# Masked tiles of the row maxima go two by two through TensorE: both products, then both masks

## The chip, the core and the metric

The kernel runs on one core of a Trainium2 chip. Its time is the device time of one execution in microseconds (us). TensorE is called PE here, its weight loads PEld, VectorE DVE, ScalarE ACT, GpSimd POOL, and SyncE, which only issues transfers, SP.

## What is computed

One transformer block on x of shape (2, 1024, 128): a modulated layer norm, latent causal attention with 16 heads, a residual, a second modulated norm, a routed feed-forward part, a residual. What matters for the change is the attention:

```
q, k, v = heads(x @ c_attn_w.T + b)                    # 16 heads of 8
q_lat, k_lat = rope(q @ q2l.T + b), rope(k @ kv2l.T + b)   # 32 latents
att = (q_lat @ wqk.T + b) @ k_lat.T / sqrt(32)         # 1024 x 1024 for each head
att = softmax(where(causal, att, -inf))
y   = att @ (v @ kv2l.T + b)
```

The softmax needs the largest score of each row. The kernel computes the scores twice: once with queries on the partitions, only to take each row's maximum, and once transposed, with that maximum already in two extra rows of the operands, for the exponentials.

## The kernel before

**Units.** Four heads of one batch make a unit: 8 units, called t = 0 to 7. A unit has NC = 12 steps, called c = 0 to 11, one for each chunk of 128 keys: steps 0 to 7 for the later half of the queries, 8 to 11 for the earlier half. In a step PE computes the transposed scores of the chunk for two pairs of heads (`scores`, L1247, two products each), ACT takes the exponentials of each pair (L493), POOL zeroes the upper triangle of a diagonal chunk (L741), and two steps later (LAG = 2) PE multiplies them with the values (`values`, L1261). The output bank O is summed over the steps of a half. ACT copies it to `oc` (L523) in step 10 for the half that ended in step 7, and in step 2 for the one that ended in step 11, and the first `values` of the next half waits for that copy. These are the `values` of chunk 8 in step 10, called V8 below, and of chunk 0 in step 2, called V0.

**Row maxima.** Between these, the unit after the present one (t + 1) gets its maxima. Its scores are cut into 38 tiles, numbered 0 to 37 (`MAXES`), each filling at most one PSUM bank of 512 columns: PE computes the product (L1222, fp32r, one matmul for each head in the tile) and DVE reduces the tile to one column (L878). A tile that reaches the diagonal gets a mask on top: a bf16 matmul (L1226) of the 128x128 identity with `maskb` adds a large negative number to what lies above the diagonal. Masked are tiles 0 to 10 and 27 to 37. Tiles 0 and 27 hold four heads (mask of 512 columns), 1, 2, 28 and 29 two (256 columns), the other masked ones one (128 columns). The tile of a row is told by its columns. Tiles are written P (product) and M (mask) with their number below, the two scores products of a step S0 and S1.

**Who also works for the unit after.** In steps 0 to 5 PE projects queries and keys of unit t + 2 (`project`, L1202, and `map_q`, L1208), ACT evicts them (L470), POOL rotates them (L661, L664) and splits the keys (L669), SP writes the pieces to a buffer in DRAM (`operands<-parts`), and SP and ACT load them from there into `stack` (`stack<-operands`, waited for by the tiles' products). The keys' load is issued once both halves were written to it.

**What sets the order.** `plan()` writes, for each of the 96 steps, a list that PE, ACT and DVE all walk: the step's tiles are dealt out in four shares, ahead of S0, ahead of S1, ahead of the values and ahead of the end, and between them stand S0, the projection, S1, the values. Products of tiles, projections and the transposes of the maxima (`turn`, L1235) and outputs (`norm`, L1270) take three PSUM banks (4, 5, 7) in rotation, in this order (`BANK`): whoever comes fourth waits in `bank_free` until the first was read. The first 31 tiles of unit 0 stand ahead of all steps (`PRE`) and go one by one; its last seven are in steps 0 to 2 of unit 0, and all 38 of unit 1 in steps 3 to 11.

Of the kernel before, what the change touches and what calls it, by code (L numbers as in the profile page):

```python
# [36 lines left out]
SR = 3 * L  # L37
# [6 lines left out]
HALVES = [1, 0]  # L44
# [3 lines left out]
NC = len(CHUNKS)  # L48
# [4 lines left out]
def max_width(i, part):  # L53

    return min(512, 128 * (i + 1) - 512 * part)
# [3 lines left out]
MAXES = [(ph, i, part, j, max(1, min(G, 512 // max_width(i, part))))  # L59
         for ph, q in enumerate(HALVES) for part in range(q, -1, -1) for i in range(4 * q, 4 * q + 4)  # L60
         for j in range(0, G, max(1, min(G, 512 // max_width(i, part))))]
# [47 lines left out]
COPY_STEP = [(LAST[ph] + LAG + 1) % NC for ph in range(2)]  # L109


def plan():

    def act_cost(g):
        t, c = divmod(g, NC)
        return (G * CHUNKS[c][4] + STEP_COST + COPY_COST * (c in COPY_STEP) + HIGH_COST * (c in KH_STEP and t + 2 < NU) +
                JOB_COST * sum((g, p) in JOBS for p in range(2)) + sum(LATE_COST + SQRT_COST * (x == ("z", 0)) for x in LATE.get((t, c), ())))

    maxes, turns = {}, {}
    for v, (first, last) in MAX_AT.items():  # L120
        items = list(range(NM_PRE if v == 0 else 0, NM))
        cost = [max_width(i, part) * n + MAX_COST for _, i, part, _, n in MAXES]
        act = [act_cost(g) for g in range(first, last + 1)]
        at, total = 0, sum(cost[m] for m in items)
        for g in range(first, last + 1):
            while items and (g == last or at + cost[items[0]] / 2 < total * sum(act[:g - first + 1]) / sum(act)):
                m = items.pop(0)
                at += cost[m]
                maxes.setdefault(g, []).append(("max", m, v))
                if m + 1 in NM_END:  # L130
                    turns.setdefault(g + 1, []).append(("turn", NM_END.index(m + 1), v))
    steps = []
    for g in range(NC * NU):
        t, c = divmod(g, NC)
        mine, order = list(maxes.get(g, ())), []
        norm = [("norm", 1, t - 1)] if c == 3 and t else [("norm", 0, t)] if c == NC - 1 else []
        for left, rest in ((4, [("scores", 0, t)]), (3, [JOBS.get((g, 0))] + [("scores", 1, t)]),
                           (2, turns.get(g, []) + [("values", 0, t)]), (1, [JOBS.get((g, 1))] + norm)):
            share = -(-len(mine) // left)
            order += mine[:share] + [x for x in rest if x]  # L140
            mine = mine[share:]
        steps.append(order)
    return steps


STEPS = plan()
# [17 lines left out]
def adaln_block(nc, d, out):  # L164
    with ExitStack() as ctx:
        def sb(name, shape, dt=F32):
            return ctx.enter_context(nc.sbuf_tensor(name, shape, dt))

        def sem(name):
            return ctx.enter_context(nc.semaphore(name))  # L170
# [14 lines left out]
        identb = sb("identb", [128, 128], BF16)  # L185
        maskb = sb("maskb", [128, 128], BF16)
# [36 lines left out]
        with ExitStack() as shared:  # L223
            stack = [shared.enter_context(nc.sbuf_tensor(f"stack{p}", [128, 2, 2, G, 512], F32R))
                     for p in range(2)]
        late, _ = sb("late", [128, 2 * G * T]), sb("late2", [128, 2 * G * T])
# [48 lines left out]
        def rope_tile(u, a, half, rot):  # L275
# [26 lines left out]
        keys_in, queries_in = ([sem(f"{name}{h}") for h in range(2)] for name in ("keys_in", "queries_in"))  # L302
# [4 lines left out]
        max_mm, max_done, nm_step, nm_done, nm_tr, nmT_done = (sem(n) for n in (  # L307
            "max_mm", "max_done", "nm_step", "nm_done", "nm_tr", "nmT_done"))
# [779 lines left out]
        def _(pe):  # L1088
            mm = nc.tensor.matmul
# [53 lines left out]
            def bank_free(kind, n, u, bank=None):  # L1143

                bank = BANK[kind, n, u] if bank is None else bank
                content_read(bank)
                last[bank] = (kind, n, u)
                return ps[:, bank, :]
# [50 lines left out]
            def project(u, n):  # L1199
                a, half, rot = PROJ[n]  # L1200
                pe.wait_ge(*((first_s8[half], (a if half else 1 - a) + 1) if u == 0 else (s8_in, 48 * u)))
                mm(bank_free("proj", n, u), wsplit[:, 2 * a + rot, :],  # L1202
                   s8[:, a, 512 * half:512 * half + 512], start=True, stop=True).then_inc(proj_mm, 1)
# [4 lines left out]
                mm(bank_free("wqk", ph, u), wqk, rope_tile(u, 0, half, 0),  # L1208
                   start=True, stop=True).then_inc(wqk_mm, 1)

            def max_scores(v, m):

                ph, i, part, j0, heads = MAXES[m]
                w = max_width(i, part)
                st = stack[v % 2]
                k0 = 512 * part
                diagonal = k0 + w == 128 * (i + 1)
                pe.wait_ge(keys_in[part], 16 * (v + 1))
                pe.wait_ge(queries_in[HALVES[ph]], 16 * (v + 1))
                bank = bank_free("max", m, v)[:, 0:heads * w].rearrange("p (j n) -> p j n", n=w)  # L1220
                for j in range(heads):
                    ins = mm(bank[:, j, :], st[0:SR, 0, i // 4, j0 + j, 128 * (i % 4):128 * (i % 4) + 128],  # L1222
                             st[0:SR, 1, part, j0 + j, 0:w],
                             start=(j == 0), stop=not diagonal, skip_group_check=True)
                if diagonal:
                    ins = mm(bank[:, :, w - 128:w], identb[:],  # L1226
                             maskb[:].rearrange("p (o n) -> p o n", o=1).to_broadcast([128, heads, 128]),
                             start=False, stop=True, skip_group_check=True)
                ins.then_inc(max_mm, 1)

            def turn(v, ph):

# [6 lines left out]
            def scores(t, c, pair):  # L1239

                _, q, k, off, w = CHUNKS[c]
                st = stack[t % 2]
                if NC * t + c >= 1:
                    pe.wait_ge(exp_done, 2 * NC * t + 2 * (c - 1) + pair + 1)
                for n in range(2):
                    j = 2 * pair + n
                    ins = mm(E[pair][:, n, 0:w], st[0:SR + 2, 1, k // 4, j, 128 * (k % 4):128 * (k % 4) + 128],  # L1247
                             st[0:SR + 2, 0, q, j, off:512], start=True, stop=True)
                ins.then_inc(score_mm, 1)

            def values(t, c):

                ph, q, k, off, w = CHUNKS[c]
                if c in DIAG:
                    pe.wait_ge(sel_done, len(DIAG) * t + DIAG.index(c) + 1)
                else:
                    pe.wait_ge(exp_done, 2 * NC * t + 2 * c + 2)
                if k == 0 and 2 * t + ph > 0:
                    pe.wait_ge(o_done, 2 * t + ph)
                for j in range(G):  # L1260
                    ins = mm(O[32 * j:32 * j + 32, off:512], vu[t % 2][:, k, j, :], probs[:, c % RING, j, 0:w],  # L1261
                             start=(k == 0), stop=(c in LAST), skip_group_check=True)
                ins.then_inc(pv_mm, 1)
# [127 lines left out]
            for t in range(NU):  # L1391
                if t < 2:
                    pe.wait_ge(key_ones, t + 1)
                for c in range(NC):
                    if c in (0, LAST[0] + 1):
                        pe.wait_ge(row_in[HALVES[CHUNKS[c][0]]], 16 * (t + 1))
                    if c == 0:
                        pe.wait_ge(vu_done, t + 1)
                    for kind, n, u in STEPS[NC * t + c]:
                        if kind == "scores":  # L1400
                            scores(t, c, n)
                        elif kind == "values" and c >= LAG:
                            values(t, c - LAG)
                        elif kind == "values" and t >= 1:
                            values(t - 1, NC + c - LAG)
                        elif kind == "max":
                            max_scores(u, n)
                        elif kind == "proj":
                            project(u, n)
                        elif kind == "wqk":  # L1410
                            map_q(u, n)
                        elif kind == "turn":
                            turn(u, n)
                        elif kind == "norm":
                            norm(u, n)
                    for kind, k in LATE.get((t, c), ()):
                        late(kind, k)
# [74 lines left out]
```

## Time and profile before

| what | value |
|---|---|
| median of 3 runs | 460.26 us (458.04 to 465.66) |
| profiled execution | 462.33 us, span 460.5 us |
| PE busy | 406.8 us (88%) |
| DVE, ACT, POOL busy | 303.9, 262.7, 190.2 us |
| mean granted PE clock | 0.939 |

The span is what the profile covers, the profiled execution's time has 1.8 us around it. The execution profiled lies 2.1 us over the median of the three runs. Matmul ends are modelled in the profile, so the distance between the starts of two matmuls is read, not their durations. A bracket behind a row gives the idle time ahead of it on its engine and who ended it.

### The profile page before, as it was taken

How to read it: one execution, taken by the hardware profiler on the slowest of the kernel's cores; microseconds unless marked ns; L12 is line 12 of the kernel's file. 1: busy time of each engine (PE TensorE's matmuls, PEld its weight loads, DVE VectorE, ACT ScalarE, POOL GpSimd, SP SyncE). 2: the span in 40 equal slices, each digit the busy share in tenths (PEclk: the TensorE clock that was granted, in tenths of full speed). 3: DMA queues.
4: the chain of work that ended last, by engine and by line, in shares of the span. 5: the costliest groups of instructions: out<-in, count | busy, mean ns of one | idle time of the engine just before them, and what ended most of it. 6: DMA issues, size and time to landing. Idle time of an engine off the chain costs nothing.

```text
span 460.5 us, 7175 instructions
## 1 busy us (share of the span) xinstructions
PE 406.8 (88%) x2394; PEld 233.4 (51%) x2394; DVE 303.9 (66%) x662; ACT 262.7 (57%) x394; POOL 190.2 (41%) x195
## 2 busy tenths in 40 slices
PE   3696887999999999998998999999889979898795
PEld 2243433554554555555455555455455543384475
DVE  6789576478857857875885777587477913514493
ACT  3254632666566667667666765866534765834450
POOL 3300256854464677469373745637101270111000
PEclk9799695599999999999999999999999998998997
DMA  8179885975851793486279249534900000001001
GB/s 268 58 239 328 218 288 163 277 203 143 270 140 69 224 284 113 138 261 154 94 224 275 96 138 283 132 130 147 273 3 1 3 2 2 0 1 47 0 1 46
DMA packets 26802, 66.06 MB, mean 143 GB/s; under 512 B 2256, under 2 KB 7152, under 8 KB 23568
## 3 DMA queue, kind: packets, MB, share of 16 engines
q1 hardware_dynamic: 24144, 54.41, 38.8%
q10 hardware_dynamic: 2624, 11.21, 9.4%
q8 instruction: 20, 0.33, 0.3%
q14 instruction: 14, 0.11, 0.1%
HBM read 34.94 MB, written 30.41 MB: 142 GB/s over the span
## 4 chain that ended last, share of the span: by engine, by line
PE 59%; DVE 12%; DMA 10%; ACT 7%; issue 5%; POOL 4%; ACTq 1%; SPq 0%; DVEq 0%
PE ps L1222 16%; PE ps L1261 12%; PE ps L1247 12%; DMA stack<-operands 5%; PE ps L1208 4%; DMA operands<-parts 3%; PE ps L1337 3%; DVE pm L878 3%; PE ps L1202 3%; PE ps L1226 3%; DMA extra<-in_vmap 2%; ACT probs L493 2%; POOL rope L661 2%; PE ps L1277 1%; ACT rope L470 1%
## 5 line engine op out<-in xcount | busy, mean ns | idle before, releaser
L878 DVE TENSOR_REDUCE pm<-ps 128x1 f32<-128x512 f32 (+3 forms) x304 | 190.1, 658 | 78.7 <-PE ps L1226 60.0
L493 ACT ACTIVATE probs<-ps 128x1024 f32<-128x1024 f32 (+1 forms) x192 | 151.3, 810 | 95.8 <-PE ps L1247 95.0
L1222 PE MATMUL ps<-stack 96*128 96x512 f32 (+3 forms) x384 | 138.1, 406 | 13.7 <-DMA stack<-operands 4.0
L1247 PE MATMUL ps<-stack 98*128 98x512 f32 (+3 forms) x384 | 115.2, 390 | 1.6 <-ACT probs L493 1.4
L1222 PEld LDWEIGHTS ps<-stack 96*128 96x128 f32 x384 | 70.5, 198 | 79.7 <-issue 69.9
L661 POOL TENSOR_TENSOR rope<-rope,tables 128x512 f32<-128x512 f32 x56 | 71.0, 1277 | 77.0 <-ACT rope L470 76.7
L741 POOL TENSOR_SCALAR_AFFINE_SELECT probs<-probs 128x512 f32<-128x512 f32 x64 | 41.3, 646 | 141.3 <-ACT probs L493 141.3
L1261 PE MATMUL ps<-probs,vu 128*32 128x512 f32 (+3 forms) x768 | 83.9, 509 | 5.4 <-ACT oc L523 5.4
L1247 PEld LDWEIGHTS ps<-stack 98*128 98x128 f32 x384 | 67.4, 198 | 18.2 <-issue 9.4
L470 ACT ACTIVATE rope<-ps,consts 128x512 f32<-128x512 f32 x56 | 38.3, 685 | 19.5 <-PE ps L1202 14.8
L1226 PE MATMUL ps<-maskb,identb 128*128 128x128 bf16 (+2 forms) x176 | 47.1, 267 | 0.0
L664 POOL TENSOR_TENSOR rope<-rope 128x512 f32<-128x512 f32 x28 | 35.7, 1275 | 2.2
L1202 PE MATMUL ps<-s,wsplit 96*128 96x512 f32 x64 | 31.5, 509 | 2.6 <-DVE s L839 1.5
L1226 PEld LDWEIGHTS ps<-maskb,identb 128*128 128x128 bf16 x176 | 18.0, 102 | 25.9 <-issue 20.6
L1261 PEld LDWEIGHTS ps<-probs,vu 128*32 128x32 f32 x768 | 15.5, 108 | 23.8 <-issue 14.6
L870 DVE SCALAR_TENSOR_TENSOR parts<-ps,bqk,parts 128x512 fp32r<-128x512 f32 x16 | 12.0, 751 | 12.0 <-ACT parts L478 11.8
L478 ACT ACTIVATE parts<-ps,bqk 128x512 fp32r<-128x512 f32 x16 | 11.0, 687 | 15.7 <-PE ps L1208 15.3
L1208 PE MATMUL ps<-rope,weights 128*128 128x512 f32 x30 | 18.8, 711 | 1.2 <-DVE rope L1014 0.9
L1202 PEld LDWEIGHTS ps<-s,wsplit 96*128 96x128 f32 x64 | 13.5, 216 | 10.8 <-issue 5.5
L669 POOL TENSOR_TENSOR parts<-rope,parts 128x512 fp32r<-128x512 f32 x14 | 17.9, 1279 | 1.6 <-ACT parts L485 1.6
L913 DVE RECIPROCAL recd<-ps 128x16 f32<-128x16 f32 x16 | 4.1, 254 | 21.3 <-PE ps L1270 21.3
L1337 PEld LDWEIGHTS ps<-w2g,parts 128*128 128x128 f32 x128 | 16.3, 209 | 1.7 <-issue 1.7
(159 smaller groups left out, 370.5 us busy)
## 6 DMA issues: line engine op xcount, KB each, us to landing
operands<-parts SPq DMA_DIRECT2D x32, 512.0 KB, 3.0
stack<-operands SPq DMA_DIRECT2D x20, 768.0 KB, 7.6
stack<-operands ACTq DMA_DIRECT2D x12, 768.0 KB, 7.7
operands<-parts SPq DMA_DIRECT2D x32, 256.0 KB, 3.4
s<-q_scratch SPq DMA_DIRECT2D x21, 256.0 KB, 4.5
q_scratch<-stack SPq DMA_DIRECT2D x4, 1024.0 KB, 9.0
xs<-in_x SPq DMA_DIRECT2D x4, 256.0 KB, 6.8
tables<-in_tables SPq DMA_DIRECT2D x1, 1024.0 KB, 7.2
```

Of the source, the lines that this page charges most:

```text
L470: nc.scalar.activation(rope_tile(u, a, half, rot), ps[:, BANK["proj", n, u], :], ACT.Identity, bias=bias).then_inc(proj_ev, 1)
L493: nc.scalar.activation(probs[:, c % RING, 2 * pair:2 * pair + 2, 0:w], E[pair][:, :, 0:w], ACT.Exp).then_inc(exp_done, 1)
L661: nc.gpsimd.tensor_tensor(r, r, table[:, 512 * half:512 * half + 512], ALU.mult).then_inc(rope_step, 1)
L664: nc.gpsimd.tensor_tensor(plain, plain, rotated, ALU.add).then_inc(rope_done, 1)
L741: nc.gpsimd.affine_select(out=p, in_=p, compare_op=ALU.is_ge, fill=0.0, base=0, pattern=[[0, G], [1, 128]], channel_multiplier=-1).then_in ...
L878: nc.vector.tensor_reduce(pm[v % 2][:, i // 4, i % 4, j:j + heads, part], ps[:, BANK["max", m, v], 0:heads * w].rearrange("p (j n) -> p j ...
L1202: mm(bank_free("proj", n, u), wsplit[:, 2 * a + rot, :], s8[:, a, 512 * half:512 * half + 512], start=True, stop=True).then_inc(proj_mm, 1)
L1208: mm(bank_free("wqk", ph, u), wqk, rope_tile(u, 0, half, 0), start=True, stop=True).then_inc(wqk_mm, 1)
L1222: ins = mm(bank[:, j, :], st[0:SR, 0, i // 4, j0 + j, 128 * (i % 4):128 * (i % 4) + 128], st[0:SR, 1, part, j0 + j, 0:w], start=(j == 0), ...
L1226: ins = mm(bank[:, :, w - 128:w], identb[:], maskb[:].rearrange("p (o n) -> p o n", o=1).to_broadcast([128, heads, 128]), start=False, sto ...
L1247: ins = mm(E[pair][:, n, 0:w], st[0:SR + 2, 1, k // 4, j, 128 * (k % 4):128 * (k % 4) + 128], st[0:SR + 2, 0, q, j, off:512], start=True, ...
L1261: ins = mm(O[32 * j:32 * j + 32, off:512], vu[t % 2][:, k, j, :], probs[:, c % RING, j, 0:w], start=(k == 0), stop=(c in LAST), skip_group ...
```

## The change

`masked(m)` tells whether tile m has a mask. `plan()` now puts two masked tiles that follow each other in a step into one group and deals out groups, not tiles, so that a share may hold an even number more. `paired()` turns the two tiles into one entry for PE: `max_scores` computes both products and then both masks. Each tile's semaphore is still raised by its mask. ACT, DVE and the table of banks walk the same steps, in the new order of tiles. The tiles ahead of the units are not paired.

```diff
+def masked(m):
+    _, i, part, _, _ = MAXES[m]
+    return 512 * part + max_width(i, part) == 128 * (i + 1)
...
+        groups = []
+        for x in mine:
+            if groups and len(groups[-1]) == 1 and masked(groups[-1][0][1]) and masked(x[1]):
+                groups[-1].append(x)
+            else:
+                groups.append([x])
         for left, rest in ((4, [("scores", 0, t)]), (3, [JOBS.get((g, 0))] + [("scores", 1, t)]),
                            (2, turns.get(g, []) + [("values", 0, t)]), (1, [JOBS.get((g, 1))] + norm)):
-            share = -(-len(mine) // left)
-            order += mine[:share] + [x for x in rest if x]
-            mine = mine[share:]
+            share = -(-len(groups) // left)
+            order += [x for group in groups[:share] for x in group] + [x for x in rest if x]
+            groups = groups[share:]
...
+def paired(order):
+    work = []
+    for kind, n, u in order:
+        if work and kind == "max" and work[-1] == ("max", n - 1, u) and masked(n - 1) and masked(n):
+            work[-1] = ("pair", n - 1, u)
+        else:
+            work.append((kind, n, u))
+    return work
...
-            def max_scores(v, m):
...
-                if diagonal:
-                    ins = mm(bank[:, :, w - 128:w], identb[:],
-                             maskb[:].rearrange("p (o n) -> p o n", o=1).to_broadcast([128, heads, 128]),
-                             start=False, stop=True, skip_group_check=True)
-                ins.then_inc(max_mm, 1)
+            def max_scores(v, *tiles):
+                banks = {}
+                for m in tiles:
...
+                    banks[m] = bank_free("max", m, v)[:, 0:heads * w].rearrange("p (j n) -> p j n", n=w)
...
+                    if not masked(m):
+                        ins.then_inc(max_mm, 1)
+                for m in tiles:
+                    if masked(m):
+                        w, heads = max_width(MAXES[m][1], MAXES[m][2]), MAXES[m][4]
+                        mm(banks[m][:, :, w - 128:w], identb[:],
+                           maskb[:].rearrange("p (o n) -> p o n", o=1).to_broadcast([128, heads, 128]),
+                           start=False, stop=True, skip_group_check=True).then_inc(max_mm, 1)
...
-                    for kind, n, u in STEPS[NC * t + c]:
+                    for kind, n, u in paired(STEPS[NC * t + c]):
...
+                        elif kind == "pair":
+                            max_scores(u, n, n + 1)
```

PE around the end of step 1 of unit 1 (units 2 to 5 have the same order), before: P3 and M3, the values of chunk 11 of the unit before, P4 and M4, the projection, P5 and M5, P6 and M6.

```order
L1222 MATMUL ps<-stack 128x384
L1226 MATMUL ps<-maskb,identb 128x128
L1261 MATMUL ps<-probs,vu 32x128 x4
L1222 MATMUL ps<-stack 128x384
L1226 MATMUL ps<-maskb,identb 128x128
L1202 MATMUL ps<-s,wsplit 128x512
L1222 MATMUL ps<-stack 128x384
L1226 MATMUL ps<-maskb,identb 128x128
L1222 MATMUL ps<-stack 128x384
L1226 MATMUL ps<-maskb,identb 128x128
```

The same place now, from P4 on (products of tiles stand at L1246, masks at L1254, projections at L1226, values at L1288):

```order
L1246 MATMUL ps<-stack 128x384
L1254 MATMUL ps<-maskb,identb 128x128
L1288 MATMUL ps<-probs,vu 32x128 x4
L1226 MATMUL ps<-s,wsplit 128x512
L1246 MATMUL ps<-stack 128x384 x2
L1254 MATMUL ps<-maskb,identb 128x128 x2
```

P3 went ahead of this place, P4 stands ahead of the values and P6 ahead of M5.

PE from the values of chunk 7 in step 9 to V8 in step 10 of unit 1, before: V7, then P34, M34, S0, P35, M35, S1, P36, M36, V8.

```order
L1261 MATMUL ps<-probs,vu 32x128 x4
L1222 MATMUL ps<-stack 128x512
L1226 MATMUL ps<-maskb,identb 128x128
L1247 MATMUL ps<-stack 128x256 x2
L1222 MATMUL ps<-stack 128x512
L1226 MATMUL ps<-maskb,identb 128x128
L1247 MATMUL ps<-stack 128x256 x2
L1222 MATMUL ps<-stack 128x512
L1226 MATMUL ps<-maskb,identb 128x128
L1261 MATMUL ps<-probs,vu 32x512 x4
```

The same place now (scores at L1274):

```order
L1288 MATMUL ps<-probs,vu 32x128 x4
L1246 MATMUL ps<-stack 128x512 x2
L1254 MATMUL ps<-maskb,identb 128x128 x2
L1274 MATMUL ps<-stack 128x256 x2
L1246 MATMUL ps<-stack 128x512
L1254 MATMUL ps<-maskb,identb 128x128
L1274 MATMUL ps<-stack 128x256 x2
L1288 MATMUL ps<-probs,vu 32x512 x4
```

P35 and M35 moved from behind S0 to ahead of it, and P36 is now the only tile between S0 and V8. V7 now stands behind S1 of step 9, no longer behind a mask.

## Rows read from the trace of the kernel before

**Rows 1.** The page: PE's busy time, and its granted clock in 40 slices.
```profile
PE 406.8 (88%) x2394; PEld 233.4 (51%) x2394; DVE 303.9 (66%) x662; ACT 262.7 (57%) x394; POOL 190.2 (41%) x195
...
PEclk9799695599999999999999999999999998998997
```

**Rows 2.** The waits: engine, line, waited for: us in total, times, longest us.
```profile
PE ps L1261 <- ACT oc L523: 5.4, 9, 1.9
...
PE ps L1222 <- DMA stack<-operands: 4.0, 4, 1.4
```

**Rows 3.** PE's timeline, step 2 of unit 3: start, us, what, [idle before].
```profile
216.21 0.39 PE L1222 MATMUL ps<-stack 96*128 96x512 f32 x1
216.44 0.23 PE L1226 MATMUL ps<-maskb,identb 128*128 128x128 bf16 x1
216.48 0.48 PE L1222 MATMUL ps<-stack 96*128 96x512 f32 x1
216.81 0.23 PE L1226 MATMUL ps<-maskb,identb 128*128 128x128 bf16 x1
216.87 1.08 PE L1208 MATMUL ps<-rope,weights 128*128 128x512 f32 x2
```

**Rows 4.** PE's timeline, step 1 of unit 3: a two-head mask, a one-head tile.
```profile
212.60 0.28 PE L1226 MATMUL ps<-maskb,identb 128*128 128x256 bf16 x1
212.64 0.48 PE L1202 MATMUL ps<-s,wsplit 96*128 96x512 f32 x1
212.95 0.63 PE L1247 MATMUL ps<-stack 98*128 98x512 f32 x2
213.42 0.34 PE L1222 MATMUL ps<-stack 96*128 96x384 f32 x1
213.60 0.23 PE L1226 MATMUL ps<-maskb,identb 128*128 128x128 bf16 x1
213.77 0.43 PE L1261 MATMUL ps<-probs,vu 128*32 128x128 f32 x8
```

**Rows 5.** PE's timeline late in unit 7: bf16 matmuls of one column, weights new for each.
```profile
415.15 0.24 PE L1345 MATMUL ps<-onesb,rope 128*128 128x1 bf16 x4
415.25 0.24 PE L1345 MATMUL ps<-onesb,tables 128*128 128x1 bf16 x4
```

**Rows 6.** The timeline of PE and ACT, step 10 of unit 3, up to V8.
```profile
242.12 0.48 PE L1247 MATMUL ps<-stack 98*128 98x256 f32 x2
...
242.64 0.60 ACT L493 ACTIVATE probs<-ps 128x512 f32<-128x512 f32 x1 [0.17 <-PE ps L1247]
...
243.13 0.58 ACT L523 COPY oc<-ps 128x512 f32<-128x512 f32 x1
...
243.86 1.06 PE L1261 MATMUL ps<-probs,vu 128*32 128x512 f32 x8 [0.34 <-ACT oc L523]
```

**Rows 7.** The chain of waits, unit 3 into unit 4: start, us, what.
```profile
239.11 4.48 DMA operands<-parts
...
243.61 6.89 DMA stack<-operands
...
250.54 0.66 PE ps L1222 x4
```

**Rows 8.** PE's timeline, step 0 of unit 3: P0's four products.
```profile
210.80 0.66 PE L1222 MATMUL ps<-stack 96*128 96x128 f32 x4 [1.30 <-DMA stack<-operands]
```

**Rows 9.** The chain of waits, steps 0 and 1 of unit 5.
```profile
291.00 0.70 ACT rope L470
...
291.84 0.48 PE ps L1222 x2
...
294.21 0.57 DVE pm L878
...
294.92 0.41 PE ps L1222
```

**Rows 10.** DVE's timeline, step 2 of unit 3: two row maxima of 512 columns.
```profile
216.71 1.29 DVE L878 TENSOR_REDUCE pm<-ps 128x1 f32<-128x512 f32 x2 [0.25 <-PE ps L1226]
```

More of the change, by code:

```diff
@@ L1209, in map_q @@
                    start=True, stop=True).then_inc(wqk_mm, 1)
-            def max_scores(v, m):
[L1213 to L1224, printed above, removed]
-                if diagonal:
-                    ins = mm(bank[:, :, w - 128:w], identb[:],
-                             maskb[:].rearrange("p (o n) -> p o n", o=1).to_broadcast([128, heads, 128]),
-                             start=False, stop=True, skip_group_check=True)
-                ins.then_inc(max_mm, 1)
+            def max_scores(v, *tiles):
+                banks = {}
+                for m in tiles:
+                    ph, i, part, j0, heads = MAXES[m]
+                    w = max_width(i, part)
+                    st = stack[v % 2]
+                    pe.wait_ge(keys_in[part], 16 * (v + 1))
+                    pe.wait_ge(queries_in[HALVES[ph]], 16 * (v + 1))
+                    banks[m] = bank_free("max", m, v)[:, 0:heads * w].rearrange("p (j n) -> p j n", n=w)
+                    for j in range(heads):
+                        ins = mm(banks[m][:, j, :], st[0:SR, 0, i // 4, j0 + j, 128 * (i % 4):128 * (i % 4) + 128],
+                                 st[0:SR, 1, part, j0 + j, 0:w],
+                                 start=(j == 0), stop=not masked(m), skip_group_check=True)
+                    if not masked(m):
[6 more added lines that the diff above has]
+                           start=False, stop=True, skip_group_check=True).then_inc(max_mm, 1)
```

## The prediction

> **What bounds the kernel now.** I read the page first. PE is busy 88% of the span and its granted clock is at the full level, 2.4 GHz, for nearly all of units 1 to 6 [rows 1]; so the price of PE's work counts, but 88% is an average. The waits come next: PE stands still for little, and for two things above all, 5.4 us in nine places for the copy of the output bank by ACT, and 4.0 us in four places for `stack<-operands`, the load of a unit's keys [rows 2]. The timelines then show the units as a beat of about 39.8 us (units 3 and 4 have their P0 at 210.80 [rows 8] and 250.54 [rows 7]). Within a unit the path leaves PE twice.
>
> First, the chain into P0 [rows 7]: POOL splits the keys in step 6, the piece is written to DRAM from 239.11 for 4.48 us, the keys' load takes 6.89 us from 243.61, and P0 starts at 250.54. Whatever PE does in steps 8 to 11 has no part in that. Units 2, 3, 4 and 6 begin their tiles that way. These are the four waits of 4.0 us in all: 1.4 at the most, in unit 6, 1.3 in unit 3 [rows 8], which leaves 1.3 for units 2 and 4, of which I give unit 4 1.0.
>
> Second, V8 [rows 6]: it waits for the copy to `oc`, which ACT makes right behind the first exponential of step 10, which needs S0 of that step. S0 starts at 242.12, V8 at 243.86, 1.74 us later, and PE is idle 0.34 us ahead of it. So V8 hangs on when S0 comes, not on how much PE has to do after it.
>
> **What a mask costs.** A 512 column product behind scores runs 0.23 us until the next matmul starts (216.21 to 216.44); one behind a mask runs 0.33 (216.48 to 216.81); the mask itself takes 0.04 of starts [rows 3]. So a one-head mask costs 0.04 + 0.10 = 0.14 us (two tiles apart by 0.365 between their masks, less 0.23: 0.13). Its own columns account for 0.05, the difference of products of 512 and 384 columns, 0.23 and 0.18 [rows 3, 4]. The rest, 0.08, is the next fp32 weight load, which a short mask doesn't cover. A bf16 weight load is another matter: four one-column matmuls with new weights each take 0.10 us, 25 ns for load and all [rows 5]. So a second mask's load lies under the first mask, and a mask ahead of a mask costs 0.05 to 0.06 us: **0.07 us less for a pair** of one-head tiles. A two-head mask costs 0.04 + (0.31 - 0.23) = 0.12 with the projection behind it [rows 4, 3], but its 256 columns need 0.107 by themselves (twice 0.053): a pair that begins with it, or with a four-head mask, gains 0.01.
>
> The Trainium skill ("TensorE: Matmul & The Clock Gate", "Back-to-back issue gap") puts 128-column matmuls with loads at some 81 ns each in a sustained stream. By that a pair would gain 0.13 - 0.08 = 0.05 us and not 0.07; PE's sum below would be 40 x 0.02 = 0.8 us smaller, 2.2. No row here has two 128-column bf16 matmuls side by side.
>
> **How much that is.** Units 1 to 5 get eight pairs each, at 0, 2, 5, 7, 9, 28, 31 and 34, of which five begin with a one-head tile: 5 x 0.07 + 3 x 0.01 = 0.38 us. Unit 0 gets 13 pairs (ten such: 0.73), unit 6 nine (five: 0.39). Sum 5 x 0.38 + 0.73 + 0.39 = 3.0 us off PE, 0.65% of the time. The question is what of it reaches the end.
>
> **Steps 1 to 7.** In units 1, 2 and 5, P2 waits for the eviction of a projection by ACT (291.00 + 0.70, P2 at 291.84 [rows 9]), behind ACT's own exponentials: saving on pair 0 is lost there. From P2 on: pair 2 gains 0.01. M4 used to be followed by the projection and P5, and P6 waited for the bank that DVE frees by reducing tile 4: 294.21 + 0.57, P6 at 294.92 [rows 9], some 0.2 us of PE idle. Now the values of chunk 11 stand between M4 and P6. DVE has tiles 2, 3 and 4 in a row: M2 at about 292.25, its reduction 0.3 later, 0.63 + 0.56 + 0.56 for the three [rows 9, 10], so P6 can go at about 294.45. PE gets there about then, 0.45 before the old time. Ahead of the query map, step 2's pairs bind PE to DVE again: the map needs tile 6's bank, and DVE does tiles 5 and 6 from 294.9 to 296.0. So 0.3 of it are kept, and by pair 9 another 0.07 would come, which I leave as margin. **Gain 0.3 us by step 3**, then nothing changes until step 8.
>
> In units 3 and 4, P0 comes later within the unit, because of the keys, and DVE starts with tile 0 and then has no rest: five reductions (three of 0.63, two of 0.56 to 0.57) from about 212.0, as M0 now stands behind P1, end at 215.0, and P6 goes at 215.15, 0.2 early. Tiles 5 and 6 follow until 216.7, and the map, which needs tile 6's bank, goes at 216.85: it stood at 216.87 [rows 3]. **Gain 0.1 us** (pair 9 alone).
>
> **Steps 8 to 10.** Dealt out in pairs, one tile more stands ahead of S0 of step 10: P35 and M35 were behind it. S0 comes later by a product, 0.23, and a mask, 0.13, less what pairs 28, 31 and 34 save, 0.15: 0.21 us. V7 and the turn stood behind masks, where their own loads cost little extra (M3 to values 0.17, against 0.13 [rows 4]), and now stand behind scores; at most 0.05 each. **Loss 0.3 us at V8**, whose idle time grows from 0.34 to about 0.8 us, as there is less work between S0 and it. Banks don't stop PE there: DVE does a tile in 0.65 us [rows 10], and there are three in 2.2 us.
>
> **Unit by unit** (x is the shift when unit 1 starts, minus is earlier). Unit 1: -0.3, +0.3. Its keys for the next are loaded from its step 6, thus 0.3 early; but unit 2's P2 waits on ACT, so unit 2 works at x. Unit 2: step 6 at x - 0.3, and unit 3's P0 waits 1.3 us for keys, which hides the +0.3 and passes on x - 0.3. Unit 3: x - 0.4 at its step 6, passed on to unit 4 likewise (1.0 us of waiting): x - 0.5 at its step 6. Its +0.3 counts, for unit 5 hangs on ACT: x - 0.2. Unit 5: x - 0.5, passed on through the keys into unit 6 (1.4 us of waiting). Unit 6: its steps 1 to 3 hang on DVE's other work and on ACT's copies, 0. In its step 9 DVE is held up by a normalisation, so P35 must wait for a reduction ahead of S0 where it used to come after it: +0.45. Unit 7 starts at x - 0.05, and has no tiles: what arrives goes to the end.
>
> **Unit 0** gives x. Steps 0 to 2, partly at the half clock (slices 6 and 7 at 0.5 [rows 1]), gain some 0.3 on three pairs. In step 4 pairs 6 and 8 stand back to back, and P9 needs tile 6's bank: 0.27 + 0.56 + 0.12 after M6, some 0.6 us of idle, of which about 0.3 come back since the tile count ahead of the map is one higher. Steps 8 to 10: +0.1 (of its three pairs, two save 0.07, and the extra product has 384 columns). x = -0.3 + 0.3 - 0.1 (pairs 0 to 4) + 0.1 = 0, between -0.7 (all savings) and +0.7; I take -0.1 for the slow clock's larger prices.
>
> **Sum**: -0.1 - 0.05 = -0.15 us on the profiled 462.33 us, which is 462.2. The median of the three runs lies 2.1 below the profiled one, so in that measure 460.26 - 0.15 = 460.1 us: no change that can be told. The gain goes into the wait at V8 and the wait for keys.
>
> **Rivals.**
> 1. *PE's saving arrives in full*, if V8 and P6 are freer than I read. For it: 88% busy, and the waits before are small. Against: rows 6. It gives 460.3 - 3.0 - five times 0.2 at P6 = 456.3 at best, 457.3 without P6.
> 2. *The later scores are paid everywhere* (slower): V8's +0.3 in seven units, +0.15 more in unit 6, and nothing won in steps 1 to 3, since both masks of a pair come after both products, M of the first 0.23 later, and DVE, which waits on the masks, starts late and holds the banks. It decides where a unit's P0 doesn't wait for keys, and if the keys' load slips with PE. 7 x 0.3 + 0.15 + 0.6 (unit 0) = +2.9: 463.1. For it: DVE had only 0.25 us of idle time ahead of such a burst [rows 10]. To be over 2% slower it would need 1.3 us a unit, or a fall of the granted clock.
> 3. *The second mask doesn't save*: its load isn't hidden, and a mask ahead of a mask costs 0.10 (the 0.04 to 0.05 of its columns and as much again): 0.03 a pair, 40 x 0.04 = 1.6 us less off PE. Nothing but rows 5 speaks against it. Of this about a third reaches the end, for the rest was lost anyway: 460.6.
>
> Between these I give my forecast 0.55, rival 1 0.2, rival 2 0.15, rival 3 0.1.
>
> **Range.** Likeliest alone 459.0 to 461.3 by unit 0's bounds and the margins. The runs of before spread over 7.6 us, so a median of a few moves by one or two by itself. With rival 1 at the lower end and rival 2 at the upper, plus one for that: 457.0 to 464.0. A difference of 2% (9.2 us) is about what can be told from no change; no case reaches it, so faster 0.02, within 0.96, slower 0.02.
>
> **What would show it.** In the profile after: two masks side by side start 0.05 to 0.06 apart (0.10: rival 3), and the matmul after the second starts 0.04 on; PE's wait for `oc` grows from 5.4 to about 8 us in all (if it stays, rival 1 or an error in step 8); P6 without wait in units 1, 2 and 5; the waits for keys at units 3, 4 and 6 as long as before or 0.3 shorter for what came late; units still 39.8 us apart. I'd be wrong if the units' beat changes by more than 0.3 us, or if PE's clock falls outside slices 4 to 7.

## The result: 1.2% slower, outside the range

The changed kernel took 465.76 us (median of 4 runs, 463.37 to 467.51) against 459.18 us for the kernel before; the ratio is 1.0121 with a 95% interval of 1.0077 to 1.0166, that is +5.6 us. Ratios leave out executions more than 1.5% above the fastest of their kernel, so they differ a little from the quotient of the medians. Measured again beside the kernel before, with 11 executions, it was +3.0 us (1.0066, 1.0030 to 1.0102). Forecast were 460.1 us, no change, and 457.0 to 464.0. The direction is that of rival 2, whose price was +2.9 us.

The page of the changed kernel answers [rows 1]: busy time, and the granted clock in 40 slices.

```profile
PE 411.5 (88%) x2394; PEld 233.0 (50%) x2394; DVE 301.4 (65%) x662; ACT 263.3 (57%) x394; POOL 190.4 (41%) x195
...
PEclk9887695599999999999999999999979999998997
```

PE is busy for 4.7 us more with the same number of matmuls. Within units 1 to 6 the clock differs in slice 29 (counted from 0), which is in unit 6. The waits of PE say more (engine, line, waited for: us, times, longest); they answer [rows 2].

```profile
PE ps L1288 <- ACT oc L547: 7.1, 9, 1.9
PE ps L1246 <- DVE pm L902: 3.5, 12, 0.8
...
PE ps L1246 <- ACT extra L573: 2.0, 2, 1.3
```

The wait for the output copy grew from 5.4 to 7.1 us in the same nine places, the wait for the keys, 4.0 us before, is no longer among the large ones (one of 0.9 us is left, in unit 2), and one for `extra`, the copy of yT in unit 6, has come up.

The time by unit, from the first scores of step 0 to those of the next unit (us, read from the timelines; the last column ends with PE's last matmul, 4.9 us before the end of the span):

| kernel | t=0 | 1 | 2 | 3 | 4 | 5 | 6 | 7 and end |
|---|---|---|---|---|---|---|---|---|
| before | 44.78 | 39.79 | 39.77 | 40.05 | 39.79 | 39.76 | 44.55 | 84.48 |
| changed | 45.48 | 40.11 | 40.31 | 40.13 | 40.17 | 40.12 | 47.01 | 82.88 |
| changed, again | 45.28 | 40.16 | 40.23 | 40.11 | 40.13 | 40.12 | 44.11 | 86.02 |

Units 1 to 5 lost 1.7 and 1.6 us (199.16, 200.84 and 200.75 in all). Units 0, 6 and 7 vary by themselves. Unit 0 as in the kernel before took 44.8 and 45.1 us in two profiles, unit 0 as in the changed kernel 45.3 to 45.8 in three: it may have lost up to half a microsecond, which such a spread doesn't settle. The part ahead of it ended between 82.6 and 84.6 us in all runs, without any order in it. That is where 1.9 us of the first pair of profiles came from.

Within unit 3, in two windows, steps 0 to 6 and steps 7 to 11; first the kernel before, then the changed one (window: length, PE, PEld, DVE, ACT, POOL busy, granted clock, DMA share, GB/s).

```profile
206.96:234.96 28.00, 26.29 (x147) 14.28 (x146) 19.01 (x34) 19.70 (x27) 18.31 (x16) 1.00 0.51 144
234.96:247.01 12.05, 11.71 (x94) 7.03 (x92) 9.43 (x18) 7.33 (x13) 7.92 (x10) 1.00 0.85 260
```

```profile
210.43:238.08 27.65, 26.78 (x147) 14.20 (x145) 18.92 (x34) 19.90 (x27) 18.34 (x16) 1.00 0.51 143
238.08:250.56 12.48, 11.83 (x94) 6.82 (x92) 9.21 (x18) 7.33 (x13) 7.93 (x10) 1.00 0.83 252
```

The late steps lost 0.43 us, at the full clock in both. The early ones gained 0.35 here, but unit 3 is the one unit where the kernel before paid for its keys; in unit 1 they gained only 0.09 (27.74 to 27.65). Step by step in unit 1: step 0 3.86 to 4.09, step 1 4.55 to 4.17, step 2 4.91 to 5.00; step 7 2.29 to 2.63, step 8 2.70 and 2.70, step 9 2.17 to 2.25, step 10 3.12 and 3.12.

Step 10 is as long as before with less work between S0 and V8. The timeline of the changed kernel in unit 3, PE and ACT, answers [rows 6]:

```profile
245.01 0.73 PE L1246 MATMUL ps<-stack 96*128 96x512 f32 x2
245.58 0.29 PE L1254 MATMUL ps<-maskb,identb 128*128 128x128 bf16 x2
245.68 0.48 PE L1274 MATMUL ps<-stack 98*128 98x256 f32 x2
...
246.20 0.60 ACT L517 ACTIVATE probs<-ps 128x512 f32<-128x512 f32 x1 [0.25 <-PE ps L1274]
...
246.69 0.58 ACT L547 COPY oc<-ps 128x512 f32<-128x512 f32 x1
...
247.41 1.07 PE L1288 MATMUL ps<-probs,vu 128*32 128x512 f32 x8 [0.65 <-ACT oc L547]
```

From S0 (245.68) to V8 (247.41) are 1.73 us, as they were 1.74; PE's idle time ahead of V8 is 0.65 instead of 0.34. The pair itself is seen too: P34 and P35, then both masks, which take 0.10 us of starts together (245.58 to 245.68).

### The profile page after: what moved, and what is told of

Same layout as the page of the kernel before. It is cut to its first block, busy times and chain, and to the rows that moved or that the text cites. A ratio compares the mean times of both kernels' runs of the same rounds, so it can differ in the third digit from the quotient of the medians.

```text
span 465.7 us, 7174 instructions
## 1 busy us (share of the span) xinstructions
PE 411.5 (88%) x2394; PEld 233.0 (50%) x2394; DVE 301.4 (65%) x662; ACT 263.3 (57%) x394; POOL 190.4 (41%) x195
## 4 chain that ended last, share of the span: by engine, by line
PE 64%; DVE 13%; ACT 8%; issue 5%; DMA 5%; POOL 3%; ACTq 2%; SPq 0%; DVEq 0%; POOLq 0%
PE ps L1246 16%; PE ps L1288 14%; PE ps L1274 13%; PE ps L1232 4%; PE ps L1226 3%; DVE pm L902 3%; PE ps L1364 3%; PE ps L1254 3%; DMA extra<-in_vmap 2%; ACT probs L517 2%; POOL rope L685 2%; DMA stack<-operands 2%; ACT rope L494 1%; PE ps L1304 1%; PE ps L1297 1%
## 5 line engine op out<-in xcount | busy, mean ns | idle before, releaser
L902 DVE TENSOR_REDUCE pm<-ps 128x1 f32<-128x512 f32 (+3 forms) x304 | 187.9, 657 | 83.7 <-PE ps L1254 65.4
L1246 PE MATMUL ps<-stack 96*128 96x512 f32 (+3 forms) x384 | 131.4, 404 | 12.9 <-DVE pm L902 3.5
L1274 PE MATMUL ps<-stack 98*128 98x512 f32 (+3 forms) x384 | 115.3, 391 | 1.4 <-ACT probs L517 1.4
L1246 PEld LDWEIGHTS ps<-stack 96*128 96x128 f32 x384 | 67.2, 197 | 80.1 <-issue 73.0
L1288 PE MATMUL ps<-probs,vu 128*32 128x512 f32 (+3 forms) x768 | 84.0, 510 | 7.1 <-ACT oc L547 7.1
L1274 PEld LDWEIGHTS ps<-stack 98*128 98x128 f32 x384 | 66.8, 197 | 18.6 <-issue 8.5
L1254 PE MATMUL ps<-maskb,identb 128*128 128x128 bf16 (+2 forms) x176 | 36.0, 263 | 0.0
L1226 PE MATMUL ps<-s,wsplit 96*128 96x512 f32 x64 | 30.1, 485 | 2.1 <-ACT probs L479 0.9
L1288 PEld LDWEIGHTS ps<-probs,vu 128*32 128x32 f32 x768 | 15.5, 109 | 29.3 <-issue 16.6
L1226 PEld LDWEIGHTS ps<-s,wsplit 96*128 96x128 f32 x64 | 12.8, 204 | 17.4 <-issue 12.8
L1254 PEld LDWEIGHTS ps<-maskb,identb 128*128 128x128 bf16 x176 | 13.0, 103 | 15.8 <-issue 10.8
L1364 PE MATMUL ps<-w2g,parts 128*128 128x128 f32 x128 | 16.9, 295 | 0.0
```

The costliest lines, as they stand in the source:

```text
L902: nc.vector.tensor_reduce(pm[v % 2][:, i // 4, i % 4, j:j + heads, part], ps[:, BANK["max", m, v], 0:heads * w].rearrange("p (j n) -> p j ...
L1226: mm(bank_free("proj", n, u), wsplit[:, 2 * a + rot, :], s8[:, a, 512 * half:512 * half + 512], start=True, stop=True).then_inc(proj_mm, 1)
L1246: ins = mm(banks[m][:, j, :], st[0:SR, 0, i // 4, j0 + j, 128 * (i % 4):128 * (i % 4) + 128], st[0:SR, 1, part, j0 + j, 0:w], start=(j == ...
L1254: mm(banks[m][:, :, w - 128:w], identb[:], maskb[:].rearrange("p (o n) -> p o n", o=1).to_broadcast([128, heads, 128]), start=False, stop= ...
L1364: ins = mm(bank[:, 128 * n:128 * n + 128], actT[:, s, f, 128 * n:128 * n + 128], w2g[:, b, f, :], start=(f == 0), stop=(f == FT - 1))
```

## Experiments

Two theories. **A**: the new order of tiles costs the time (a tile more ahead of S0 in the late steps). **B**: the pairs as such cost it, since the first mask comes a product later and DVE gives the banks back later.

### The changed kernel again

No edit.

> The changed kernel once more, beside the kernel before. In the first pair of profiles the work ahead of unit 0, which is the same in both, ended 1.9 us later in the changed kernel. If that is a difference of single executions, this run shows +3.5 to +5 us over the kernel before and another start of unit 0; if the change somehow moves it, unit 0 starts 1.9 us late again and the total is +5.5 us or more.

+3.0 us (1.0066, 1.0030 to 1.0102; 464.94 us), a little under what was expected. Unit 0 started at 82.59 us, as in the kernel before, and the units 1 to 5 came out as in the first profile within 0.1 us. The 1.9 us ahead of unit 0 were a matter of the single execution.

### The new order without pairs, and pairs in the old order

```diff
-                    for kind, n, u in paired(STEPS[NC * t + c]):
+                    for kind, n, u in STEPS[NC * t + c]:
```

> The new order of tiles, but each tile's mask right behind its product. Theory A: the changed kernel plus what pairs save where PE is not waiting, so +4 to +7 us against the kernel before. Theory B: most of the loss is gone, 0 to +2 us.

+1.8 us (1.0039, 1.0010 to 1.0069). Units 1 to 5: 40.07 to 40.10, so 1.3 us lost in them.

```diff
-            if groups and len(groups[-1]) == 1 and masked(groups[-1][0][1]) and masked(x[1]):
+            if False:
```

> Tiles are dealt out to the shares as before, one by one; only those masked tiles that already stood side by side (0/1, 5/6 and 7/8 in units 1 to 5) go as pairs. Theory A, the order costs the time (tiles ahead of S0, P4 and P6 at their banks) and pairs as such save 0.07 us each: 0 to -1.5 us against the kernel before. Theory B, the late first mask costs the time (DVE starts late and gives the banks back late, whatever the order): +1 us or more, with new idle time of PE in steps 1 and 2.

+3.8 us (1.0082, 1.0043 to 1.0120). Units 1 to 4 took 39.97 to 40.03 us; unit 5 took 40.79, because its keys were late (P0 at 4.12 us after the unit's start, against 2.50). Both totals lie in the ranges of theory B. The steps say otherwise, **neither theory holds by itself**: order without pairs costs, and so do pairs without the new order. Unit 1 tells them apart:

| steps of unit 1 | before | changed | order alone | pairs alone |
|---|---|---|---|---|
| 0 to 1 | 8.41 | 8.26 | 8.15 | 8.48 |
| 2 | 4.91 | 5.00 | 4.96 | 5.06 |
| 7 to 9 | 7.16 | 7.58 | 7.72 | 7.17 |

In steps 0 to 2 the order gains 0.21 us, and the pairs on top of it take 0.15 of these back. In steps 7 to 9 the order costs 0.56 and the pairs save 0.14 of that, close to the three pairs' 0.15 of the prediction. So pairs save where PE alone is the bound and cost where it waits for banks that DVE frees.

### By steps

```diff
-            if groups and len(groups[-1]) == 1 and ...
+            if c >= 7 and groups and len(groups[-1]) == 1 and ...
-                    for kind, n, u in paired(STEPS[NC * t + c]):
+                    for kind, n, u in (paired(STEPS[NC * t + c]) if c >= 7 else STEPS[NC * t + c]):
```

> Groups and pairs only in steps 7 to 11 (tiles 27 to 37); steps 0 to 6 as before. If the extra tile ahead of S0 of step 10 and the longer idle time at the first values of step 10 carry the loss: +0.35 us in each unit that does not start on the keys' load, some +2 to +4 us in all, with unit 6's normalisation among it. If steps 0 to 3 carry it: under +1 us.

+1.7 us (1.0036, 1.0008 to 1.0063), a little under the range, and units 1 to 5 took 40.20 to 40.28. The late steps carry the loss of the units: 2.0 us in five.

With `c < 7` in both places:

> Groups and pairs only in steps 0 to 6; steps 7 to 11 as before. The prediction had this part as a gain of 0.3 us in units 1, 2 and 5 and 0.1 in 3 and 4, about -1 us in all. The present theory (the changed kernel's steps 0 to 3 come out only 0.06 us shorter a unit, because tile 4 waits for the bank of tile 2, whose mask now comes behind tile 3's product, and P1's wait for ACT no longer has M0 in it): units 1 to 5 between 39.7 and 39.9 us, -0.5 to +1.5 us in all with what unit 0 and 6 add.

+1.2% (1.0120, 1.0084 to 1.0156), which missed the expectation, although units 1 to 5 came out at 39.69 to 39.75 us, 0.6 us less than before in all. Of the 4.5 us by which its profiled execution is longer, 3.5 are in unit 6 and 1.5 ahead of unit 0. The window is unit 6, columns as above:

```profile
327.66:375.67 48.01, 43.69 (x252) 25.21 (x250) 31.80 (x78) 23.86 (x33) 5.13 (x9) 0.86 0.17 39
```

48.0 us at a mean clock of 0.86, where the kernel before took 44.55 at 0.96, the changed one 47.01 at 0.93, and the changed one in its second profile 44.11 at 1.00.

### Tile 0 by itself

```diff
-        if work and kind == "max" and work[-1] == ("max", n - 1, u) and masked(n - 1) and masked(n):
+        if work and n > 1 and kind == "max" and work[-1] == ("max", n - 1, u) and masked(n - 1) and masked(n):
```

> The changed kernel, but PE does tiles 0 and 1 (and only these) one by one, so that M0 lies in P1's wait again. Step 0 should fall from 4.10 to 3.87 us. If P2 is pinned by ACT's eviction of the projection (P2 stands 5.03 to 5.08 us after the unit's start in nearly all units of all kernels so far), step 1 takes as much more and units 1 to 5 stay at 40.1 us; if the late M0 carries part of the loss by keeping DVE and the banks behind, they fall to 39.9.

Step 0 fell to 3.88 us and step 1 rose to 4.39, their sum 8.27 against 8.26; units 1 to 5 stayed at 40.12 to 40.16. P2 is pinned by ACT. In all, +1.1% (1.0113, 1.0083 to 1.0143), no gain on the changed kernel. P2 starts 5.03 to 5.09 us after the unit's start in the kernel before and in all experiments but for late keys. In the kernel before, units 1 to 5: 5.03, 5.04, 5.40, 5.09, 5.04. P0 stood at 2.48, 2.86, 3.84, 3.54 and 2.50.

### Unit 6

```diff
+            if t < 6 and groups and ...
+                    for kind, n, u in (paired(STEPS[NC * t + c]) if t < 6 else STEPS[NC * t + c]):
```

> The changed kernel with unit 6 in the old order and without pairs. If unit 6 carries its share (the wait of P1 for the copy of yT with no S0 ahead of it, and tile 30 behind S0 of step 8): unit 6 at about 43 to 44.5 us instead of 44.1 to 48.0, and the whole +1.5 to +2.5 us over the kernel before, what units 0 to 5 lose. If unit 6 is only noise of the clock: as the changed kernel, +3 us and more.

+2.5 us (1.0055, 1.0026 to 1.0085; 462.55 us). Unit 6 took 42.48 us at the full clock, less than expected:

```profile
333.26:375.74 42.48, 38.25 (x251) 22.30 (x250) 31.96 (x78) 23.76 (x33) 5.12 (x9) 1.00 0.19 43
```

Against 44.11, also at the full clock, in the changed kernel's second profile: the change costs 1.6 us in unit 6. Of them 0.94 lie in steps 0 to 2 (15.60 against 14.66), and 0.80 in steps 7 and 8 (6.34 against 5.54), 0.11 of which come back in step 9. Other profiles with unit 6 at the full clock bear this out: steps 0 to 2 took 14.66 to 14.68 us in three kernels with the old order there whose P0 waited under 0.4 us for its keys, 14.95 with the order alone, and 15.07 in the changed kernel with tiles 0 and 1 one by one; steps 7 to 11 took 13.01 to 13.03 in the old order, 13.45 with the order alone and 13.70 to 13.71 as changed. The totals can't confirm it: +2.5 and +3.0 us have overlapping intervals.

The same profile shows something else, in unit 4, which is that of the changed kernel. Three windows of it, columns as above:

```profile
248.82:254.00 5.18, 4.53 (x29) 2.65 (x28) 1.56 (x5) 3.56 (x6) 1.52 (x3) 1.00 0.99 239
254.50:264.00 9.50, 9.50 (x32) 5.92 (x32) 4.31 (x8) 4.95 (x8) 5.65 (x5) 0.50 0.17 44
265.00:293.14 28.14, 27.29 (x174) 14.37 (x167) 21.35 (x39) 17.53 (x27) 15.05 (x16) 1.00 0.60 190
```

PE's granted clock fell to 0.50, the level of 1.2 GHz, and unit 4 took 44.32 us instead of 40.1. Ahead of the fall PE had waits of 0.7 us for `oc`, 0.4 for `nmT` and 0.3 for `rope`, the same as in the changed kernel's second profile, where unit 4 ran at 1.00.

```diff
+            if t == 6 and c == 1 and groups and len(groups[-1]) == 1 and masked(groups[-1][0][1]) and x[1] == 1:
+        if work and n == 1 and kind == "max" and ...
+                    for kind, n, u in (paired(STEPS[NC * t + c]) if t == 6 and c == 1 else STEPS[NC * t + c]):
```

> The kernel before with one pair only: tiles 0 and 1 in unit 6, ahead of S0 of step 1 (which also moves tile 2 ahead of S1 and tile 3 ahead of the values there). P1 waits for the copy of yT by ACT; before, S0 was ahead of it. If PE's idle time of 1.2 to 1.4 us there lets the granted clock fall: steps 0 and 1 of unit 6 1 to 4 us longer, with a stretch at 1.2 GHz around 330 to 345 us, +1 to +4 us in all. If the wait only moves: within 0.5 us.

+0.18% (0.9987 to 1.0049), within what can be told. Steps 0 to 2 of unit 6 took 15.14 us, half a microsecond more than the 14.66 of the old order at the full clock, and the clock did not fall in this profile. Its mechanism is seen in the changed kernel's timeline, PE and ACT, at the start of unit 6's tiles:

```profile
333.17 0.66 PE L1246 MATMUL ps<-stack 96*128 96x128 f32 x4
...
334.35 0.59 ACT L573 COPY extra<-ps 128x512 f32<-128x512 f32 x1 [0.69 <-ACT nmT L532]
335.08 0.47 PE L1246 MATMUL ps<-stack 96*128 96x256 f32 x2 [1.25 <-ACT extra L573]
335.40 0.50 PE L1254 MATMUL ps<-maskb,identb 128*128 128x512 bf16 x2
335.65 0.72 PE L1274 MATMUL ps<-stack 98*128 98x512 f32 x2
```

P1 needs the bank that yT leaves, and with the pair, M0 and S0 must wait behind P1. In a kernel whose unit 6 is in the old order (that of the next experiment), M0 and S0 fill the time and 0.70 us of idling are left:

```profile
329.28 0.64 PE L1246 MATMUL ps<-stack 96*128 96x128 f32 x4
329.76 0.39 PE L1254 MATMUL ps<-maskb,identb 128*128 128x512 bf16 x1
329.80 0.81 PE L1274 MATMUL ps<-stack 98*128 98x512 f32 x2
331.32 0.47 PE L1246 MATMUL ps<-stack 96*128 96x256 f32 x2 [0.70 <-ACT extra L573]
```

With `c < 7 and t < 6` in both places:

> Groups and pairs only in steps 0 to 6 of units 0 to 5. Units 1 to 5 were 39.70 us with them (39.83 on average before). If that is real and unit 6 was what made the run with steps 0 to 6 slow: -0.5 to -1 us against the kernel before, at its edge of what can be measured. If it is slower than before by 1 us or more, the loss of steps 0 to 6 is not in unit 6.

+0.27% (0.9993 to 1.0062). Units 1 to 5 took 39.67 to 39.73 and unit 6 42.49, but the total shows no gain (-0.3 to +2.9 us). The 0.6 us of the units is too small for what else varies, and this run doesn't show that the loss with steps 0 to 6 lies in unit 6 alone.

### The copy ahead of the exponential

If V8 hangs on ACT's chain, moving the copy ahead should free it.

```diff
+                            if n == 0 and c == COPY_STEP[0]:
+                                o_copy(t, 0)
                             exps(t, c, n)
...
-                            if n == 0 and c == COPY_STEP[0]:
-                                o_copy(t, 0)
```

> The kernel before, with one edit: in step 10 ACT copies the output bank ahead of the first exponential, no longer behind it. If the first values of step 10 hang on S0, exponential, copy, as the rows say, PE's 0.34 us of idle time there goes and nothing takes its place: each unit 0.3 us shorter (39.45), -1.5 to -2.5 us in all. If the values then wait for something else (chunk 8's triangle, or PE meets the next exponential later by 0.6 us): under 0.1 us a unit.

> The changed kernel with the same edit. If the 0.4 us that steps 7 to 9 lose in each unit is the tile ahead of S0, and the values' wait behind it is what keeps it from coming back in step 10, step 10 falls from 3.12 to about 2.4 us and the units to 39.4 us: 0.7 us a unit off the changed kernel, some 1 to 2 us under the kernel before. If pairs delay DVE and the banks in steps 7 to 10 as well, step 10 stays over 2.7 us and the gain is that of the same edit in the kernel before, 0.3 us a unit.

The mechanism was right in both, and both totals were wrong. In the kernel before, step 10 fell from 3.12 to 2.71 us and units 1 and 2 to 39.35 and 39.37; in the changed kernel step 10 fell to 2.39 and the same units to 39.38 and 39.39. Steps 7 to 11 of unit 1 then differ by 0.09 us (11.65 and 11.74) instead of 0.43, so V8's wait makes nearly the whole difference of the late steps. But then the keys came too late: units 3 to 5 took 40.24, 45.97 and 41.89 us in the first, 41.47, 41.50 and 46.60 in the second, and the totals were +0.59% (1.0007 to 1.0112) and +1.43% (1.0091 to 1.0196). The two profiled executions, 472.58 and 472.19 us, are among the longer ones of their kernels (459.61 to 473.96 and 464.95 to 475.66 us), so the sizes in units 3 to 5 are those of single long executions. The waits and the clock of the first:

```profile
PE ps L1222 <- DMA stack<-operands: 8.0, 5, 2.0
...
PE ps L1261 <- ACT oc L523: 1.9, 1, 1.9
```

```profile
PEclk9997695599999999999997699899989999997998
```

The nine waits for the copy are one, and the four for the keys are five and twice as long in all. In unit 3 P0 waited 1.90 us at the full clock. In units 4 and 5 the granted clock was below the full level too (0.85 and 0.96). That it fell because of these waits is not shown: it fell in unit 4 of the kernel with unit 6 as before without any wait for keys.

Last, pairs in steps 0 to 6 of units 0 to 5, and the copy first in unit 6 alone:

> The parts that helped: groups and pairs in steps 0 to 6 of units 0 to 5, and ACT's copy ahead of the exponential in step 10 of unit 6 alone, where no keys' load follows. 5 x 0.13 + 0.42 = 1.1 us under the kernel before if both hold; no gain if unit 7 waits for something else.

+0.13% (0.9975 to 1.0051): step 10 of unit 6 fell to 2.70 and units 1 to 5 were 39.70 to 39.73, as expected, but the total can't be told from the kernel before, and the expected gain of 1.1 us is not seen. None of the versions beats it.

## Why the prediction was wrong, step by step

**What a pair saves: right.** Two masks behind two products take 0.10 us of starts, the second 0.07 behind the first and the next scores 0.03 behind the second, where two alone took 0.04 each and another product's load in the open. In steps 7 to 9 pairs 28, 31 and 34 save 0.14 (0.15 forecast). Rival 3, whose masks stand 0.10 apart, falls. The Trainium skill's 81 ns for a 128-column matmul with load ("TensorE: Matmul & The Clock Gate", "Back-to-back issue gap") would have put the second mask 0.08 behind the first; the trace has 0.07, which decides.

**"Gain 0.3 us by step 3": wrong, it was 0.09.** P6 went without its wait, as forecast, and P2 stood where ACT puts it. Missed was the bank of P4, which is that of P2: M2 now comes behind P3, DVE starts tile 2 later, and P4 waits for it. And the query map did wait for tile 6's bank, whose mask is later by a product as well. DVE's timeline in the changed kernel, steps 1 and 2 of unit 1:

```profile
135.84 1.16 DVE L902 TENSOR_REDUCE pm<-ps 128x2 f32<-128x512 f32 x2 [0.30 <-PE ps L1254]
137.20 0.56 DVE L902 TENSOR_REDUCE pm<-ps 128x1 f32<-128x384 f32 x1 [0.20 <-PE ps L1254]
138.43 1.02 DVE L902 TENSOR_REDUCE pm<-ps 128x1 f32<-128x384 f32 x2 [0.67 <-PE ps L1254]
139.71 0.69 DVE L902 TENSOR_REDUCE pm<-ps 128x1 f32<-128x512 f32 x1 [0.26 <-PE ps L1254]
```

DVE idles ahead of each pair. P4 starts at 136.68, 0.15 us after tile 2's reduction ends (136.53), and the query map at 139.59, 0.14 after tile 6's (139.45). With three banks a pair leaves one for the rest. This is rival 2's argument, which the sum had left out in units 1, 2 and 5.

**"Loss 0.3 us at V8": right in kind, too small.** Steps 7 to 9 got 0.42 us longer and S0 to V8 stayed at 1.73 us; the copy-first runs took the wait away. The idle time of PE ahead of V8 came to 0.65 us where about 0.8 was forecast, its waits for `oc` to 7.1 us in all where about 8 was.

**"The wait of 1.3 us for keys hides the +0.3": wrong in its mechanism.** The sum let the keys' waits of 0.3, 1.3, 1.0 and 1.4 us swallow what comes late. But P2 waits for ACT anyway, at 5.03 us after the unit's start. A P0 that comes by 3.5 us costs nothing, one at 3.84 costs 0.37 (P2 at 5.40), as in unit 3. So of the 2.6 us of keys' waits in units 2 to 4, 0.4 were on the path; the rest ran beside ACT's wait and could not absorb a later start. When the units grew to 40.1 us the waits vanished but for 0.9 us in unit 2. The full loss then counts in every unit: 0.42 - 0.09 = 0.33 us, five times, less the 0.28 us by which unit 3 of the kernel before was longer than its neighbours, is 1.4 us of the 1.6 to 1.7 seen.

**"Unit 6: 0, and +0.45 in step 9": wrong.** It was +1.6 us at the full clock. In steps 0 to 2 the order alone costs 0.29 us (14.95 against 14.66), the pairs another 0.65, of which 0.53 are the pair 0/1, which puts M0 and S0 behind P1's wait for yT (15.60 against 15.07). In steps 7 to 11 the order costs 0.44 and the pairs 0.25. There tile 30 now comes ahead of S1 of step 8 and stands for a bank while DVE reduces:

```profile
368.20 0.41 PE L1246 MATMUL ps<-stack 96*128 96x384 f32 x1 [0.79 <-DVE pm L902]
```

Where the forecast and the measurement part, in its own terms: units 1 to 5 were to bring 0.5 us and cost 1.6. Of these 2.1 us, 0.9 are the +0.3 that keys were to hide in units 2, 3 and 5, 0.6 the larger loss at V8, 0.4 the smaller gain; 0.2 are left over. Unit 6 adds 1.2 (1.6 against 0.45), the largest single term.

1.6 and 1.6 us make 3.2, against 3.0 (1.4 to 4.7) in the second measurement. That they agree so well is in part luck, for unit 0 may add up to 0.5, and the kernel before lost clock in unit 6 as well in its profile (0.96). The first measurement's 5.6 is more. Its profile has unit 6 at 47.0 us with a clock of 0.93. Why the clock falls there in some executions (48.0 us at 0.86 with pairs in steps 0 to 6) and not in others (44.1 at 1.00) is open. Longer idle times of PE stand ahead of it, but the one pair by itself didn't bring it about, and in unit 4 of the kernel with unit 6 as before it fell without any longer idle time. So what of the first 5.6 us lies over 3.2 has no shown cause.

## What to carry to other kernels

Before a wait is counted as a cushion, look for what the same instruction, or the next one on its engine, would wait for if that wait were gone: here 1.3 us of waiting for a load were worth 0.37. Batching two steps of a producer to save on weight loads puts back what the consumer gets first and ties up one more buffer; with three buffers this took back 0.15 us of the 0.21 that the order had gained in steps 0 to 2. And a unit in a beat with a load issued one unit ahead may not be shortened at PE alone: where units 1 and 2 took 39.35 to 39.39 us P0 of unit 3 waited 1.8 to 1.9 us for its keys, where they took 39.7 to 39.8 between 0 and 1.3. A single profile is weak evidence for a few us: the same instructions took 40.1 or 44.3 us, by the granted clock alone.

## What the runs showed of the hardware

Two bf16 matmuls of 128 columns side by side, each with its own weight load, followed by an fp32 load, took 0.10 us of starts together, at the full clock. And PE's clock isn't only a matter of the start, nor here of a wait that the profile shows: in one execution it fell to 0.50 in the middle of unit 4, with PE busy for 4.53 of the 5.18 us ahead and for all of the 9.50 us at the lower level, while the same instructions with the same waits ran at 1.00 in another execution, and a unit with a wait of 1.90 us for `stack<-operands` ran at 1.00.
